# The third LayerNorm and the router of a decoder block: row scaling on ScalarE, epsilon and shift on GpSimd, router matmuls with the tokens as the stationary operand

## What was changed

`h3` is now written by ScalarE as scale times x plus bias, with the bias `-mean * rstd`. GpSimd adds epsilon, takes the power, and makes that bias, one column each. VectorE keeps the add, the statistics and their aggregation. The small columns have four buffers instead of two. The router's matmul has the transposed tokens as stationary operand and the router's weights (8 columns) as moving one, so its result has tokens on the partitions and goes straight where the routing reads it; the copy of the logits and the transposes back are gone. On ScalarE the order is: normalise tile t, then copy the transposed tile t-1.

```diff
@@ gpsimd
             for t in range(TILES):
-                c = t % 2
+                c = t % NH
+                pool.wait_ge(ln3["aggr"], t + 1)
+                if t >= NH:
+                    pool.wait_ge(ln3["out"], t - NH + 1)
+                pool.tensor_scalar(ve3[:, c:c + 1], mv3[:, c, 1:2], EPS, None, ALU.add).then_inc(ln3["var"], 1)
                 pool.wait_ge(ln3["var"], t + 1)
-                pool.tensor_tensor(rs3[:, c:c + 1], ve3[:, c:c + 1], mhalf[:, 0:1], ALU.pow)\
-                    .then_inc(ln3["rstd"], 1)
+                pool.tensor_tensor(rs3[:, c:c + 1], ve3[:, c:c + 1], mhalf[:, 0:1], ALU.pow).then_inc(ln3["rstd"], 1)
+                pool.wait_ge(ln3["rstd"], t + 1)
+                pool.tensor_scalar(nb3[:, c:c + 1], mv3[:, c, 0:1], -1.0, rs3[:, c:c + 1], ALU.mult, ALU.mult)\
+                    .then_inc(ln3["shift"], 1)
@@ scalar
-            def lgT_out(q):
-
-                act_e.wait_ge(lgT_full, 4 * q + 4)
-                if q >= 2:
-                    act_e.wait_ge(logits_full, 4 * q - 4)
-                act_e.activation(lgT[:, q % 2, :], ps[0:NX, 5 + q % 2, :], ACT.Copy).then_inc(lgT_ready, 1)
-
-            for t in range(TILES):
+            def normalise(t):
+
+                if t == 0:
+                    for m in range(2):
+                        act_e.wait_ge(xsplit_stored[m], 32 * NX)
+                    act_e.wait_ge(dsplit_stored, 32 * NX)
+                act_e.wait_ge(ln3["shift"], t + 1)
+                if t >= NH:
+                    act_e.wait_ge(h3T_full, t - NH + 1)
+                    act_e.wait_ge(h3_stored[t % NH], 16 * (t // NH))
+                act_e.activation(h3[:, t % NH, :], X[:, t, :], ACT.Identity, bias=nb3[:, t % NH:t % NH + 1],
+                                 scale=rs3[:, t % NH:t % NH + 1]).then_inc(ln3["out"], 1)
+
+            def h3T_out(t):
+
                 act_e.wait_ge(h3T_full, t + 1)
                 if t >= 2:
-                    act_e.wait_ge(lgT_full, t - 1)
+                    act_e.wait_ge(logits_full, t - 1)
                 act_e.activation(h3T[:, t % 2, :, :], ps[:, 2 + t % 2, :].rearrange("p (c q) -> p c q", c=EC),
                                  ACT.Copy).then_inc(h3T_ready, 1)
-                if t % 4 == 0 and t >= 4:
-                    lgT_out(t // 4 - 1)
-            lgT_out(TILES // 4 - 1)
+
+            for t in range(TILES):
+                normalise(t)
+                if t >= 1:
+                    h3T_out(t - 1)
+            h3T_out(TILES - 1)
@@ vector
-            def normalise(t):
...
-                dve.tensor_scalar(h3[:, t % NH, :], X[:, t, :], mv3[:, t % 2, 0:1],
-                                  rs3[:, t % 2:t % 2 + 1], ALU.subtract, ALU.mult)\
-                    .then_inc(ln3["out"], 1)
-
             for t in range(TILES):
                 dve.wait_ge(x2T_full, t + 1)
                 dve.tensor_tensor(X[:, t, :], ps[:, t % 2, :], X[:, t, :], ALU.add).then_inc(x2_ready, 1)
-                if t >= 1:
-                    normalise(t - 1)
                 dve.wait_ge(x2_ready, t + 1)
                 dve.bn_stats(st3[:, t % 2, :], X[:, t, :]).then_inc(ln3["stats"], 1)
                 dve.wait_ge(ln3["stats"], t + 1)
-                dve.bn_aggr(mv3[:, t % 2, :], st3[:, t % 2, :]).then_inc(ln3["aggr"], 1)
-                dve.wait_ge(ln3["aggr"], t + 1)
-                dve.tensor_scalar(ve3[:, t % 2:t % 2 + 1], mv3[:, t % 2, 1:2], EPS, None, ALU.add)\
-                    .then_inc(ln3["var"], 1)
-            normalise(TILES - 1)
+                if t >= NH:
+                    dve.wait_ge(ln3["out"], t - NH + 1)
+                dve.bn_aggr(mv3[:, t % NH, :], st3[:, t % 2, :]).then_inc(ln3["aggr"], 1)
@@ tensor
             def router(t):
+
                 pe.wait_ge(h3T_ready, t + 1)
-                if t % 4 == 0 and t >= 8:
-                    pe.wait_ge(lgT_ready, t // 4 - 1)
-                q = P * (t % 4)
                 for c in range(EC):
-                    mm = pe.matmul(ps[0:NX, 5 + t // 4 % 2, q:q + P], wr[:, c, :], h3T[:, t % 2, c, :],
+                    mm = pe.matmul(ps[:, 4, NX * t:NX * t + NX], h3T[:, t % 2, c, :], wr[:, c, :],
                                    start=(c == 0), stop=(c == EC - 1))
-                mm.then_inc(lgT_full, 1)
-
-            def logits_back(q):
-
-                pe.wait_ge(lgT_ready, q + 1)
-                for t in range(4 * q, 4 * q + 4):
-                    pe.transpose(ps[:, 4, NX * t:NX * t + NX], lgT[:, q % 2, P * (t % 4):P * (t % 4) + P],
-                                 ident[0:NX, 0:NX]).then_inc(logits_full, 1)
+                mm.then_inc(logits_full, 1)
 
             for t in range(TILES + 3):
                 if t < TILES:
                     x2_T(t)
                 if 2 <= t < TILES + 2:
                     h3_T(t - 2)
                 if t >= 3:
                     router(t - 3)
-                if t % 4 == 0 and t >= 8:
-                    logits_back(t // 4 - 2)
-            logits_back(TILES // 4 - 1)
```

More of the change, by code:

```diff
@@ L142, in decoder_block @@
         h3T = at("h3T", [P, 2, EC, P], CB + 12)
-        lgT = at("lgT", [NX, 2, 4 * P], CB + 16)
         logits = at("logits", [P, TILES, NX], CB + 8)
@@ L183, in decoder_block @@
         st3 = at("st3", [P, 2, 6], 205)
-        mv3 = at("mv3", [P, 2, 2], 205.0625)
-        ve3 = at("ve3", [P, 2], 205.125)
-        rs3 = at("rs3", [P, 2], 205.15625)
+        mv3 = at("mv3", [P, NH, 2], 205.0625)
+        ve3 = at("ve3", [P, NH], 205.09375)
+        rs3 = at("rs3", [P, NH], 205.125)
+        nb3 = at("nb3", [P, NH], 205.15625)
         gcol = at("gcol", [P, 4], 205.1875, U32)
@@ L262, in decoder_block @@
         x2T_full, x2_ready = sem("x2T_full"), sem("x2_ready")
-        ln3 = {k: sem(f"ln3_{k}") for k in ("stats", "aggr", "var", "rstd", "out")}
+        ln3 = {k: sem(f"ln3_{k}") for k in ("stats", "aggr", "var", "rstd", "shift", "out")}
         h3_stored = [sem(f"h3_stored{r}") for r in range(NH)]
         h3T_full, h3T_ready = sem("h3T_full"), sem("h3T_ready")
-        lgT_full, lgT_ready, logits_full = sem("lgT_full"), sem("lgT_ready"), sem("logits_full")
+        logits_full = sem("logits_full")
         tables = sem("tables")
```

## The computation

```python
x = x + attn(layernorm(x), Wq, bq, Wk, bk, Wv, bv, Wo, bo)      # x: (8, 256, 512) float32
x = x + xattn(ctx, ctx, layernorm(x), ssm_kernel, D, 8)         # long convolution mixer
x = x + ffn(layernorm(x), w_router, w1, w2, w3)                 # the part the change touches

def layernorm(x, eps=1e-5):
    return (x - mean(x)) / sqrt(var(x) + eps)                   # over the 512 columns

def ffn(h, w_router, w1, w2, w3):                               # 8 experts of width 352, top 2
    logits = h @ w_router.T                                     # (2048, 8)
    scores, idx = top_k(softmax(logits), 2)
    scores = scores / sum(scores)
    cw = einsum('tk,tke->te', scores, one_hot(idx, 8))
    out = 0
    for e in range(8):
        out += cw[:, e:e+1] * (silu(h @ w1[e].T) * (h @ w3[e].T) @ w2[e].T)
    return out
```

## Baseline

| What | Value |
|---|---|
| median time | 1005.17 us |
| profiled execution: its own time, its span | 1002.4 us, 1000.7 us |
| share of the chain that ended last | PE 54%, DMA 18%, DVE 12%, issue 9%, POOL 2%, ACT 2% |
| granted TensorE clock, 650 to 675 us, and in the two slices of 25 us behind | 0.9, then 0.5 and 0.6 of full speed |
| PE, one tile at about 657 us: L1456, L1464 (4 instructions each), L1474 (8) | 0.66, 0.66, 1.04 us |
| PEld, the same: L1456, L1464, L1474 | 0.42, 0.42, 0.75 us |
| POOL L595, the power on one column | 0.54 us |
| POOL L496, an add on one column, at 702 us | 0.20 us |
| ACT L802, copy of a 128x512 tile from PSUM | 0.60 us |
| ACT L796, copy of the logits; then PE L1482 (4) | 0.60, 0.42 us |

### Profiler output for the unedited kernel

How to read it: one execution, slowest core, us unless ns; L and a number is a source line. 1 busy time by engine, 2 the same in 40 slices (tenths; PEclk the granted TensorE clock), 3 DMA queues, 4 the chain that set the end, 5 groups by cost and what they waited for, 6 DMA issues and landing times.

```text
span 1000.7 us, 17328 instructions
## 1 busy us (share of the span) xinstructions
PE 874.2 (87%) x5242; PEld 707.5 (71%) x5243; DVE 616.8 (62%) x1811; ACT 351.3 (35%) x959; POOL 337.7 (34%) x359
## 2 busy tenths in 40 slices
PE   3989998989999997599888998494799999999993
PEld 3877776777777775466555666364699999998893
DVE  6577867686866867379998889787222222222221
ACT  3364635464545654122222122130133333323331
POOL 5100100000100000477776764220344554464433
PEclk9999989899899987699999999695699999999997
DMA  9000000000000060257788888798768878865544
GB/s 342 12 2 1 2 1 2 0 0 0 0 1 2 2 252 1 89 201 261 280 301 275 283 291 290 289 339 325 273 198 271 262 187 259 280 142 121 114 84 94
DMA packets 44738, 153.39 MB, mean 153 GB/s; under 512 B 5392, under 2 KB 5392, under 8 KB 44048
## 3 DMA queue, kind: packets, MB, share of 16 engines
q1 hardware_dynamic: 30176, 121.57, 33.3%
q0 software_dynamic: 8896, 20.98, 10.8%
q10 hardware_dynamic: 5616, 10.23, 2.8%
HBM read 87.92 MB, written 64.83 MB: 153 GB/s over the span
## 4 chain that ended last, share of the span: by engine, by line
PE 54%; DMA 18%; DVE 12%; issue 9%; POOL 2%; SPq 2%; ACT 2%; DVEq 0%; POOLq 0%; ACTq 0%
PE ps L1274 15%; PE ps L1537 15%; DMA split_weights<-xlo 9%; PE ps L1558 8%; DMA split_down<-dlo 6%; PE ps L1331 4%; PE ps L1344 3%; PE ps L1530 2%; DVE sc L941 2%; PE ps L1284 1%; PE ps L1358 1%; PE ps L1548 1%; ACT sc L714 1%; DVE sc L925 1%; DVE hn L897 1%
## 5 line engine op out<-in xcount | busy, mean ns | idle before, releaser
L1436 PE MATMUL ps<-kv,strip 128*128 128x320 f32 x640 | 183.9, 449 | 20.6 <-DMA strip<-kern_rows 11.3
L1436 PEld LDWEIGHTS ps<-kv,strip 128*128 128x128 f32 x640 | 124.8, 197 | 79.6 <-issue 30.5
L1537 PE MATMUL ps<-whl,xgTh 128*128 x624 | 156.9, 334 | 4.2 <-issue 2.2
L714 ACT ACTIVATE sc<-sc,nm 128x128 f32<-128x128 f32 (+1 forms) x256 | 112.8, 445 | 23.7 <-DVE nm L929 23.4
L1537 PEld LDWEIGHTS ps<-whl,xgTh 128*128 128x128 f32 x624 | 108.2, 191 | 13.9 <-issue 12.4
L1229 DVE TENSOR_TENSOR guTl<-ps,guTh 128x384 fp32r<-128x384 f32 x39 | 21.8, 558 | 143.7 <-ACT guTh L828 143.7
L1537 PE MATMUL ps<-whl,xgTl 128*128 x312 | 101.5, 325 | 0.0
L501 POOL TENSOR_TENSOR rs<-ve,mhalf 128x2 f32<-128x2 f32 x16 | 11.4, 714 | 264.0 <-DVE ve L892 264.0
L1331 PE MATMUL ps<-kT,qT 32*128 32x128 f32 (+1 forms) x512 | 71.2, 368 | 15.9 <-DVE mx L925 15.9
L1558 PE MATMUL ps<-wd,guTh 128*128 (+1 forms) x234 | 82.9, 409 | 1.5 <-DVE guTl L1229 1.5
L560 POOL TENSOR_TENSOR kv<-cx 128x1280 f32 (+1 forms) x32 | 74.3, 2336 | 18.9 <-PE ps L1436 18.3
(11 more groups left out here) (182 smaller groups left out, 1784.9 us busy)
## 6 DMA issues: line engine op xcount, KB each, us to landing
whl<-split_weights SPq DMA_DIRECT2D x32, 704.0 KB, 7.3
wd<-split_down SPq DMA_DIRECT2D x16, 768.0 KB, 11.8
split_weights<-xhi SPq DMA_DIRECT2D x16, 704.0 KB, 6.2
split_weights<-xlo SPq DMA_DIRECT2D x16, 704.0 KB, 7.1
slot_rows<-yo ACTq DMA_DIRECT2D x39, 256.0 KB, 2.9
strip<-kern_rows SPq DMA_DIRECT2D x32, 256.0 KB, 4.8
cx<-ctx_rev SPq DMA_DIRECT2D x1, 6144.0 KB, 18.7
draw<-w_down SPq DMA_DIRECT2D x8, 768.0 KB, 4.3
```

Of the source, the lines that this page charges most:

```text
L714: ins = act_e.activation(s_t, s_t, ACT.Exp, bias=nm[:, h, t:t + 1], accum_out=sums[:, h, t:t + 1])
L1436: mm = pe.matmul(convolved(r)[:, B * lo:B * lo + B, 0:PAIRS], strip[:, r, P * (lo - m):P * (lo - m) + P], kv[:, r, B * m:B * m + B, :], st ...
L1537: mm = pe.matmul(ps[:, bank_w, 0:F], rows[:, r % 2, c, :], whl[:, bass.ds(e, 1), m, part, F * c:F * c + F].squeeze(1), start=(c == 0 and i ...
```

## Timing with the edit

Run time went up by 1.2%.

The kernel after the change takes 1016.21 us (median of 4 runs, 1013.87 to 1016.54), before 1004.41 us (4 runs, 999.29 to 1006.29). The ratio is 1.0122, with a 95% interval of 1.0095 to 1.0148: slower by about 12 us, where 1000.0 us was forecast. The profiled execution took 1013.87 us, with a span of 1012.1 us.

The account below looks back on a forecast made before the run. TensorE's order was to bound the stage at 1.95 us a tile: norm 3 at 646.5 us, norm 15 at 670, about 2.4 us more to the logits at 672.3, 5.3 us earlier; 1000.0 us predicted, range 997.0 to 1003.0.

Parts of the forecast that it names:

- VectorE bounds the stage before the change, and the moved work frees it: In the normalisation stage VectorE's five operations take 2.25 us a tile; the change leaves 1.55, about 1.65 with waits.
- A loop of 5.8 us for three tiles, through TensorE's order and the three other engines, sets the new pace, 1.95 us a tile: TensorE's transposes of tile t+3 wait behind h3 of tile t and router of t-1: 0.27 us a tile less than before.
- A router with 128-column weight loads costs 0.9 us: On TensorE, one tile's router, with eight weight loads now 128 columns wide, as in the transposes, takes 0.9 us.
- From the start of a tile's transposes to its `h3` it is 4.2 us, and the whole loop 5.8: Chain through four engines about 4.2 us; ScalarE's copy of the previous tile (0.65) and a router (0.9) make 5.8.
- The normalisation of tile 3 comes 6.35 us after the first, and from the start of the last one to the logits it is 2.4 us instead of 4.2: Stage's ends: first normalisation at 640.15 us, norm 3 at 646.5, norm 15 at 670, then two copies and a router.
- The stores of `h3` may come late at a faster pace: With late stores, ScalarE's two copies and a longer chain make 2.3 us a tile; time then about 1006 us.
- the way to a time that is not lower: GpSimd's one-column operations cost as much as the power, and h3 stores come late: about 1006 us; slower 0.04, within 0.3% 0.14.
- All behind the logits moves along unchanged: Routing and the experts' tiles after the logits keep their length, starting about 5.3 us earlier.
- the forecast gain: Logits come at about 672.3 us, 5.3 us earlier; faster by over 0.3% had a chance of 0.82.

## Review

### Why the prediction was wrong

The main cause of the slower time is TensorE's clock. The new router multiplies with 8 moving columns instead of 128, and with it the granted clock in this stage was 0.5 (1.2 GHz) from about 653 us to the end, where it had been 1.0 (2.4 GHz). TensorE's own work on a tile, four transposes, four more and the router, then takes 0.95 + 0.85 + 1.51 = 3.31 us, against 2.22 us a tile before, which VectorE set. The stage, from the first normalisation to the reading of the logits, went from 37.48 to 46.74 us in the profiles. That is 9.3 of the 11.4 us between the two profiled spans; the stage also began 2.6 us later, which I take as spread, and what lies behind it was 0.5 us shorter.

Three kernels show the cause. The new router alone, in the kernel before, gave 1018.01 us against 1003.68 for the kernel before; there the clock never rose in the stage, which took 51.78 us. The changed kernel with the old router put back took 1003.52 us, and its clock stayed at 1.0 once it had risen. The changed kernel with only the router's moving operand widened to 128 columns, by repetition, took 999.62 us at a clock of 1.0.

The profiled execution was the fastest of four after the change (1013.87 us), with a mean granted clock of 0.904. The three slower ones (1016.09 to 1016.54 us) had 0.899 to 0.901, as did the executions with the new router alone (0.898 to 0.901). So in them the clock was probably up for less of the stage, or not at all; they have no trace that shows it.

Point by point:

- **VectorE bounds the stage before the change, and the moved work frees it.** Right. Its five operations filled 2.25 us a tile; after the change it is 1.56 us, and it waits 1.67 us in every tile. GpSimd's power was as close a bound: in the profile before, at 657.37 us, it took 0.54 us and ended 0.03 us after VectorE's add, with the normalisation waiting for both.
- **A loop of 5.8 us for three tiles, through TensorE's order and the three other engines, sets the new pace, 1.95 us a tile.** This step failed. From 653 us on the profile after the change has no such loop in its chain: TensorE works without a wait, at 3.31 us a tile. The durations behind 1.95 us (0.70 for four transposes, 0.9 for a router) were those of the high clock. I allowed for a low clock at the start only, and took the 1.0 that the kernel before shows from 650 to 675 us as given, though the change rebuilt the matmuls under which it was granted. No way to a slower time that I named goes through the clock.
- **A router with 128-column weight loads costs 0.9 us.** Right at the high clock: 0.88 us for eight at 652.40 us after the change, 0.98 with 128 moving columns. At the low clock it is 1.51. The Trainium skill, page "TensorE: Matmul & The Clock Gate", section "LDWEIGHTS (loading the stationary operand)", gives the load's time as its columns over 1.2, in ns; worked out from that page, an estimate of 0.85 us for eight. The traces agree at the high clock, and not at the low one.
- **From the start of a tile's transposes to its `h3` it is 4.2 us, and the whole loop 5.8.** Right where the clock stayed high, but in part by luck. With the widened router it was 657.94 - 653.66 = 4.28 us: ScalarE's normalisation took 0.81 us where I put 0.6, and GpSimd's two small operations 0.22 and 0.26 where I put 0.20 each, but the four transposes took 0.45 where I put 0.70. Behind it came not ScalarE's copy (0.65) but TensorE's transposes of `h3`, which also took 0.65 us, and a router of 0.99. That makes 5.97 us for three tiles, 1.99 us a tile.
- **The normalisation of tile 3 comes 6.35 us after the first, and from the start of the last one to the logits it is 2.4 us instead of 4.2.** The second was mis-sized even at the high clock. With the widened router tile 3 came 648.34 - 642.49 = 5.85 us after the first, but from the start of the last normalisation to the logits it was 676.40 - 672.88 = 3.52 us. It was shorter than the old 4.23 us, but by 0.7 and not by 1.8. I had put two copies and one router there; in the trace TensorE was busy with an earlier router until 674.08 us, and then came the last transposes, 0.44 us, and two routers, 1.86 us. After the change the low clock made it 689.52 - 683.53 = 5.99 us.
- **The stores of `h3` may come late at a faster pace.** Named in the prediction as part of the way to a time that is not lower. It was not the cause, but it is real: with the widened router one normalisation started some 0.7 us late for a store, and with the old router put back one started about 0.5 us late.
- **All behind the logits moves along unchanged.** Right: 323.1 us before, 322.6 after, 322.7 with the widened router.

Where the clock stayed high, the forecast gain was there in the main: 4.06 us of the 5 I had put. Moving the rows off VectorE while keeping the old router gained nothing that can be measured (1003.52 against 1003.68 us). Its tiles came faster, 2.09 us each in the middle, but in its profile the clock rose only 7 us into the stage, where it had taken 5 before, the wait for a store came in, and from the start of the last normalisation to the logits it was 681.69 - 676.74 = 4.95 us, with the copy and the transposes back still there.

### What to carry to other kernels

A sum over TensorE's rows holds only at the clock of those rows. When a change turns matmuls with many moving columns into ones with few, work its stage out at both levels of the clock, and do not take TensorE's busy share as a sign that the high one will be granted. If the clock turns out to have fallen, repeating the moving columns can be tried. Here that cost little, 0.98 instead of 0.88 us for eight matmuls, and the kernel took 999.62 instead of 1016.21 us.

### What the runs showed of the hardware

TensorE's clock fell in a stretch in which the engine was busy for 4.79 of 5 us, and it stayed down for over 30 us (to the end of the stage) while the profile showed it busy for 5.00 of every 5 us. The Trainium skill, page "TensorE: Matmul & The Clock Gate", section "Part 1: The HAM clock gate", says that the clock is set by how busy TensorE has been, and that activity lets it rise. For the busy time of the profile this case does not bear that out: 4.65 of 5 us with 128 moving columns went with 1.00, and 5.00 of 5 us with 8 moving columns went with 0.50, over the same weight loads. Where the two differ, the measurement decides.

A ScalarE activation from SBUF to SBUF on 128x512 with a scale and a bias per partition took 0.81 us, and the copy of the same size from PSUM 0.57 to 0.60 us.
